# Up and gate products of a ternary FFN: two by two blocks by seven products in place of eight

### Which function is being tuned?

```python
x = layernorm(u + (butterfly(u @ W_b_rank @ W_b_state) @ W_c_rank @ W_c_model + D_vec * u))
def ternary_quant(w):
    scale = mean(abs(w)) + 1e-8
    return clip(round(w / scale), -1, 1) * scale      # W_up, W_gate: 8192 x 2048, W_down: 2048 x 8192
hidden = silu(x @ wu.T) * (x @ wg.T)
out = layernorm(x + hidden @ wd.T)
```

### What was edited?

Two hidden chunks by 1,024 tokens by 2,048 features are taken as a two by two block product: weight blocks B11, B12, B22, B21 of 128 by 1,024 (half a chunk each), token and feature halves of x in x11, x12, x22 and four sums of them (xs1 to xs4), which VectorE makes in the first stage. For each of the 64 groups of two chunks TensorE makes 7 products of 8 matmuls, where it made 64 matmuls. VectorE makes four differences of ternary blocks (t1 to t4) and two additions of results for each group; ScalarE makes three PSUM copies. In the gate stage ScalarE makes the first quantising pass of B11, and VectorE then does min and max in one pass. Loads are pieces of 0.5 MB, three buffers for the weights to be quantised and six for the sums; the sums come at fixed places of ScalarE's program, four pieces a group and one more in some. The stores of z go over SyncE's queue, six of them in groups 4 to 9. The two gate chunks that were kept from the sums are loaded again.

```diff
+            def product(bank, x, w, fresh):
+                for c in range(8):
+                    mm = e.matmul(bank[:], w[:, 128 * c:128 * (c + 1)], x[:, HALF * c:HALF * (c + 1)],
+                                  start=(fresh and c == 0), stop=(c == 7), skip_group_check=True)
+                mm.then_inc(t_p, 1)
...
-                        mm = e.matmul(pp[:, 512 * h:512 * (h + 1)], tern[n % 3][:, 128 * c:128 * (c + 1)],
-                                      s_fm[:, T * c + 512 * h:T * c + 512 * (h + 1)],
-                                      start=(c == 0), stop=(c == DC - 1))
+                e.wait_ge(v_q, q_idx(g, B11) + 1)
+                product(ba, x11, blk[r["b11"]], True)
+                e.wait_ge(v_t, v_t_t1(g))
+                product(bd, xs1, blk[r["t1"]], True)
+                e.wait_ge(a_cp, 3 * g + 1)
+                e.wait_ge(v_t, v_t_t2(g))
+                product(ba, xs2, blk[r["t2"]], False)
+                e.wait_ge(v_q, q_idx(g, B21) + 1)
+                product(bb, x12, blk[r["b21"]], False)
...
+                e.wait_ge(a_cp, 3 * g + 3)
+                e.wait_ge(v_t, v_t_t3(g))
+                product(ba, xs3, blk[r["b12"]], False)
+                product(bc, xs4, blk[r["b22"]], False)
+                e.wait_ge(v_add, 2 * g + 1)
+                e.wait_ge(v_t, v_t_t4(g))
+                product(ba, x22, blk[r["t2"]], False)
...
+            for g in range(4, 2 * G):
+                for p in (B12, B11, B22, B21):
+                    load_piece(q_idx(g, p), half_of(*piece_of(g, p)))
+                if 4 <= g < 10:
+                    store_z(g - 4)
...
+            for g in range(2 * G):
+                ba, bb, bc, bd = pb[4 * (g % 2):4 * (g % 2) + 4]
+                e.wait_ge(t_p, 7 * g + 1)
+                e.copy(out=bb[:], in_=ba[:]).then_inc(a_cp, 1)
+                if g >= G and g < 2 * G - 1:
+                    i = load_of(q_idx(g + 1, B11))
+                    e.wait_ge(d_q[i % 3], 16 * (i // 3 + 1))
+                    e.wait_ge(v_t, v_t_t1(g))
+                    e.activation(out=blk[roles[g + 1]["b11"]][:].bitcast(I16), in_=stq[i % 3][:], func=AF.Copy,
+                                 scale=col(1, 0)).then_inc(a_qa, 1)
+                sums(g, 0)
+                e.wait_ge(t_p, 7 * g + 2)
+                if g:
+                    e.wait_ge(v_add, 2 * g)
+                e.copy(out=p5c[:], in_=bd[:]).then_inc(a_cp, 1)
+                sums(g, 1)
+                e.wait_ge(t_p, 7 * g + 3)
+                e.copy(out=bc[:], in_=ba[:]).then_inc(a_cp, 1)
+                sums(g, 2)
...
+                quant(g + 1, B12)
+                quant(g + 1, B11)
+                t1(g + 1)
+                if g != G - 1:
+                    t4(g)
+                gate_11(g)
+                quant(g + 1, B22)
+                add_22(g)
+                t2(g + 1)
+                gate_22(g)
+                t3(g + 1)
+                add_12(g)
+                quant(g + 1, B21)
+                gate_12(g)
...
+                e.tensor_tensor(out=part(xs1), in0=q21, in1=part(x22), op=ALU.add).then_inc(v_cmb, 1)
+                e.tensor_tensor(out=part(xs3), in0=part(x11), in1=q21, op=ALU.subtract).then_inc(v_cmb, 1)
...
+                e.tensor_tensor(out=part(xs2), in0=part(xs1), in1=part(x11), op=ALU.subtract).then_inc(v_cmb, 1)
...
+                e.tensor_tensor(out=part(xs4), in0=part(x12), in1=part(xs2), op=ALU.subtract).then_inc(v_cmb, 1)
```

More of the change, by code:

```diff
@@ L48, in build_core @@
     d_q = [sem(f"d_q{i}") for i in range(3)]
-    d_s = [sem(f"d_s{i}") for i in range(4)]
+    d_s = [sem(f"d_s{i}") for i in range(6)]
     d_st = [sem(f"d_st{t}") for t in range(TT)]
@@ L99, in build_core @@
         rb = [s.enter_context(nc.sbuf_tensor(f"rb{i}", [64, 128], BF16)) for i in range(2)]
-        s.enter_context(nc.sbuf_tensor("pad", [128, 2432 + CH], F32))
-        junk = s.enter_context(nc.sbuf_tensor("junk", [128, CH], BF16))
+        with ExitStack() as s2:
+            junk = s2.enter_context(nc.sbuf_tensor("junk", [128, CH], BF16))
+        a21 = [s.enter_context(nc.sbuf_tensor(f"a21_{i}", [128, PC], FP16)) for i in range(2)]
+        ident = s.enter_context(nc.sbuf_tensor("ident_s", [128, 128], F32))
+        identb = s.enter_context(nc.sbuf_tensor("identb", [128, 128], FP16))
+    blk = [EN(nc.sbuf_tensor(f"blk{i}", [128, PC], BF16)) for i in range(7)]
+    stq = [EN(nc.sbuf_tensor(f"stq{i}", [128, PC], F32)) for i in range(3)]
+    sts = [EN(nc.sbuf_tensor(f"sts{i}", [128, PC], F32)) for i in range(2)]
+    p5c = EN(nc.sbuf_tensor("p5c", [128, HALF], F32))
     with ExitStack() as s:
+        z0 = s.enter_context(nc.sbuf_tensor("z0", [128, TT * 512], F32))
+        z1 = s.enter_context(nc.sbuf_tensor("z1", [128, TT * 512], F32))
         z2 = s.enter_context(nc.sbuf_tensor("z2", [128, TT * 512], F32))
-    sts = [EN(nc.sbuf_tensor(f"sts{i}", [128, CH], F32)) for i in range(2)]
-    stq = [EN(nc.sbuf_tensor(f"stq{i}", [128, CH], F32)) for i in range(3)]
-    tern = [EN(nc.sbuf_tensor(f"tern{i}", [128, CH], BF16)) for i in range(3)]
+    x11 = EN(nc.sbuf_tensor("x11", [128, 8 * HALF], FP16))
+    x12 = EN(nc.sbuf_tensor("x12", [128, 8 * HALF], FP16))
     with ExitStack() as s:
@@ L120, in build_core @@
         g2t_s = s.enter_context(nc.sbuf_tensor("g2t_s", [128, 64], F32))
[L121 to L124, removed]
+    x22, xs1, xs2, xs3, xs4 = [EN(nc.sbuf_tensor(f"x{k}", [128, 8 * HALF], FP16))
+                               for k in ("22", "s1", "s2", "s3", "s4")]
     zb = [z0, z1, z2, z3]
@@ L140, in build_core @@
     ps_s = [ps_s0, ps_s1]
-    ps = [EN(nc.psum_tensor(f"ps{i}", [128, T], F32)) for i in range(4)]
+    pb = [EN(nc.psum_tensor(f"pb{i}", [128, HALF], F32)) for i in range(8)]
     def col(m, k):
         return hc[:, 4 * m + k:4 * m + k + 1]
[L148 to L156, removed]
@@ L158, in build_core, with piece_of, q_idx, on_scalar @@
-    stq_chunks = [n for n in range(RES, 3 * EC) if n not in (EC, EC + 1)]
-    gate_buf = [sts[0], sts[1], slot[15], slot[14]]
+    B12, B11, B22, B21 = range(4)
+    def piece_of(g, p):
+        return 2 * g + (p in (B12, B22)), int(p in (B22, B21))
+    def q_idx(g, p):
+        return 4 * g + (p if g else (1, 0, 2, 3)[p])
+    def on_scalar(g, p):
+        return g > G and p == B11
+    def scalar_before(idx):
+        return len([g for g in range(G + 1, 2 * G) if q_idx(g, B11) < idx])
+    def down_idx(n, h):
+        return 256 + 2 * (n - 128) + h
@@ new lines, in half_of, with load_of, quant_src @@
+    def half_of(n, h):
+        return (wu_in, wg_in, wd_in)[n // 64][n % 64][:, PC * h:PC * (h + 1)]
+    def load_of(idx):
+        return idx - 2 * RES
+    def quant_src(g, p):
+        n, h = piece_of(g, p)
+        return slot[n][:, PC * h:PC * (h + 1)] if n < RES else stq[load_of(q_idx(g, p)) % 3][:]
+    roles = [dict(b12=0, b11=1, t1=2, b22=3, t2=4, b21=5, free=6)]
+    for _ in range(2 * G):
+        r = roles[-1]
+        roles.append(dict(b12=r["free"], b11=r["b11"], t1=r["t1"], b22=r["b21"], t2=r["b12"],
+                          b21=r["b22"], free=r["t2"]))
@@ new lines, in v_t_t1, with v_t_t2, v_t_t3, v_t_t4 @@
+    def v_t_t1(g):
+        return 1 if g == 0 else 4 * g + (g == G)
+    def v_t_t2(g):
+        return 4 * g + 2
+    def v_t_t3(g):
+        return 4 * g + 3
+    def v_t_t4(g):
+        return 4 * g + (4 if g in (G - 1, 2 * G - 1) else 5)
+    def tern_down(n, h):
+        last = roles[2 * G - 1]
+        if n >= 188:
+            return ternx[n - 188][:, PC * h:PC * (h + 1)]
+        return blk[last[("free", "b11", "t1", "b21", "b12", "b22")[(2 * (n - 128) + h) % 6]]][:]
+    def mm_done(n):
+        b, g = (n - 128) // 16, n % 16
+        return (t_bt, 8 * (b + 1)) if g == 15 else (t_mm, n - 127 - b)
@@ L169, in sum_next @@
     def sum_next(j):
-        later = [i for i in range(j + 1, 2 * EC) if sum_buf(i) == sum_buf(j)]
+        later = [i for i in range(j + 1, 4 * EC) if sum_buf(i) == sum_buf(j)]
         return later[0] if later else None
     def sum_src(j):
[L174 to L187, removed]
+        return half_of(EC + j // 2, j % 2)
     def sum_chunk(i):
@@ L227, in load_z, with store_z, load_piece @@
                             in_=z_scr[:, :, 512 * n:512 * (n + 1)].rearrange("t p x -> p t x")).then_inc(d_z[n], 16)
[L229 to L238, removed]
+            e.wait_ge(v_st, len(vec) + 3)
+            e.wait_ge(a_wst, len(sca) + 4)
+            e.wait_ge(t_y, 4 * TT)
+            e.wait_ge(t_sT, 2 * TT)
+            e.wait_ge(t_r, TT)
+            e.wait_ge(v_z, 4 * TT)
+            def store_z(t):
+                e.dma_start(out=z_scr[t], in_=slot[8 + t][:]).then_inc(d_st[t], 16)
+            def load_piece(idx, src):
+                i = load_of(idx)
+                if i >= 3:
+                    e.wait_ge(v_q, idx - 2)
+                e.dma_start(out=stq[i % 3][:], in_=src).then_inc(d_q[i % 3], 16)
+            store_z(7)
+            store_z(6)
```

(158 more changed lines are left out.)

165 lines of the change are left out of this document (84 added, 81 removed).

### What did one profiled run look like?

How to read it: one execution, slowest core, us unless ns; L and a number is a source line. 1 busy time by engine, 2 the same in 40 slices (tenths; PEclk the granted TensorE clock), 3 DMA queues, 4 the chain that set the end, 5 groups by cost and what they waited for, 6 DMA issues and landing times.

```text
span 1579.1 us, 17172 instructions; the slowest of 8 cores (1575.6 to 1579.1 us)
## 1 busy us (share of the span) xinstructions
PE 1417.6 (90%) x6584; PEld 659.9 (42%) x6625; DVE 625.6 (40%) x706; ACT 485.0 (31%) x530; POOL 48.8 (3%) x49
## 2 busy tenths in 40 slices
PE   6433219999999999999999999999999999999997
PEld 3322104444444444444444444444444444444443
DVE  2754534322332232234444444444422432533345
ACT  2665533544544445423333333330011000000105
POOL 1222100000000000000000000000000000000000
PEclk9666559999999999999999999999999999999999
DMA  9999998899999999859999999994545544444635
GB/s 296 335 337 332 340 307 270 287 333 329 329 329 330 325 341 329 286 185 339 332 330 334 334 331 337 326 322 151 196 162 210 193 154 160 151 145 158 213 134 213
DMA packets 62307, 428.14 MB, mean 271 GB/s; under 512 B 6529, under 2 KB 6529, under 8 KB 11409
## 3 DMA queue, kind: packets, MB, share of 16 engines
q1 hardware_dynamic: 42320, 282.61, 52.5%
q10 hardware_dynamic: 18754, 136.04, 26.4%
q0 software_dynamic: 1152, 8.39, 1.3%
HBM read 410.23 MB, written 16.78 MB: 270 GB/s over the span
## 4 chain that ended last, share of the span: by engine, by line
PE 85%; DMA 9%; DVE 2%; ACT 2%; issue 1%; SPq 0%; ACTq 0%; DVEq 0%
PE ps L420 56%; PE ps L429 26%; DMA slot<-w_up 4%; DMA slot<-u 3%; PE ps_u L350 1%; DMA dv_s<-d_vec 1%; ACT ost L573 1%; ACT slot L468 1%; DVE bnst L647 1%; PE ps_r L361 0%; PE ps_u L292 0%; DVE acc_u L630 0%; PE ps_f L321 0%; DVE z L703 0%; DVE slot L643 0%
## 5 line engine op out<-in xcount | busy, mean ns | idle before, releaser
L420 PE MATMUL ps<-s_fm,tern 128*128 128x512 f16 x4096 | 885.4, 379 | 0.0
L420 PEld LDWEIGHTS ps<-s_fm,tern 128*128 128x128 bf16 x4096 | 401.0, 98 | 483.9 <-issue 1.8
L694 DVE TENSOR_SCALAR tern<-stq,hc 128x2048 int16<-128x2048 f32 x178 | 229.1, 1287 | 743.1 <-PE ps L420 500.6
L429 PE MATMUL ps<-tern,hid 128*128 128x512 bf16 x1881 | 412.3, 379 | 2.1
L429 PEld LDWEIGHTS ps<-tern,hid 128*128 128x128 bf16 x1920 | 187.9, 98 | 226.5
L525 ACT ACTIVATE sts<-sts 128x2048 f32<-128x2048 f32 x96 | 183.2, 1909 | 257.9 <-DMA sts<-w_down 247.7
L563 ACT ACTIVATE z<-z,nmr,rstd 128x512 f32<-128x512 f32 x32 | 23.0, 800 | 404.2 <-DMA z<-z_scr 404.2
L697 DVE TENSOR_SCALAR tern<-tern 128x2048 bf16<-128x2048 int16 (+2 forms) x191 | 130.9, 686 | 20.7 <-DVE tern L694 0.5
L549 ACT ACTIVATE hid<-ps,hc 128x1024 bf16<-128x1024 f32 x64 | 71.2, 1115 | 203.7 <-PE ps L420 200.0
L350 PE MATMUL ps_u<-ident_s,slot 128*128 128x128 f32 x128 | 30.5, 417 | 74.0 <-DMA slot<-u 65.7
L468 ACT ACTIVATE slot<-slot 128x2048 f32<-128x2048 f32 x37 | 70.5, 1911 | 51.4 <-DMA slot<-w_up 51.2
(11 more groups left out here) (87 smaller groups left out, 300.3 us busy)
## 6 DMA issues: line engine op xcount, KB each, us to landing
sts<-w_down ACTq DMA_DIRECT2D x64, 1024.0 KB, 9.6
stq<-w_down SPq DMA_DIRECT2D x64, 1024.0 KB, 4.8
slot<-w_up SPq DMA_DIRECT2D x63, 1024.0 KB, 23.1
stq<-w_gate SPq DMA_DIRECT2D x62, 1024.0 KB, 9.7
stq<-w_up SPq DMA_DIRECT2D x56, 1024.0 KB, 13.8
sts<-w_gate ACTq DMA_DIRECT2D x34, 1024.0 KB, 18.6
slot<-w_gate ACTq DMA_DIRECT2D x30, 1024.0 KB, 19.9
slot<-u SPq DMA_DIRECT2D x8, 1024.0 KB, 28.4
```

The costliest lines, as they stand in the source:

```text
L420: mm = e.matmul(pp[:, 512 * h:512 * (h + 1)], tern[n % 3][:, 128 * c:128 * (c + 1)], s_fm[:, T * c + 512 * h:T * c + 512 * (h + 1)], start ...
L429: mm = e.matmul(ps[t // 2][:, 512 * (t % 2):512 * (t % 2 + 1)], hid[:, T * (4 * g + k) + 128 * t:T * (4 * g + k) + 128 * (t + 1)], tern_of ...
L694: e.tensor_scalar(out=steps, in0=src[:, lo:hi], scalar1=col(m, 0), scalar2=1.0, op0=ALU.mult, op1=ALU.min).then_inc(v_qa, 1)
```

### How fast was the old version?

| what | value |
|---|---|
| time, median of three | 1576.38 us |
| the profiled execution: its own time | 1580.62 us |
| its span, slowest core (all cores) | 1579.1 us (1575.6 to 1579.1) |
| mean granted clock of TensorE, all cores | 0.948 to 0.952 |
| busy: TensorE | 1417.6 us (90%) |
| busy: VectorE, ScalarE | 625.6 us (40%), 485.0 us (31%) |
| bytes moved | 428.14 MB, mean 271 GB/s |
| chain that ended last: TensorE, DMA | 85%, 9% |

### Faster or slower?

The edit cost 10.4% of the run time.

The changed kernel took 1744.76 us (median of four; the kernel before 1576.51 us on the same chip). One of the four executions was in a slower state of the chip (1811.68 us, one die at granted clocks of about 0.81), and the ratios of this document are taken without such executions: 1.1038 times as long, 95% interval 1.0957 to 1.1120. The kernel was forecast at 1526 us and came out about 164 us slower than before.

A forecast was written before the change was run, and what follows sets the result against it. DMA was expected to set the up and gate stages at 825 us, 60 us fewer than 885.4; with 5 us for late handovers and 5 us for x sums and first-group start, 1576.4 - 60 + 5 + 5 gave about 1526 us, range 1496 to 1556.

The forecast's parts named there:

- The limit of TensorE: Up and gate stages: 3,584 matmuls instead of 4,096, about 775 us instead of 885.4, at most 111 us less.
- The rate of the loads: Up and gate stages: 268 MB over the queues at 328 to 332 GB/s takes 808 to 818 us.
- What a late load holds: Up and gate stages: sums now stand between ScalarE's PSUM copies, so a late load holds TensorE; some loss, within 825 us.
- smaller buffers: Up and gate stages: some loss from them, taking the 808 to 818 us of loads to 825 us.
- VectorE: Gate stage: 10.7 to 13.2 us a group before gaps, fitting tightly at the low end; 5 us added for late handovers.
- First stage: Sums of x in the first stage and the slower start of the first group add about 5 us.
- The way to the other side: Differences at 1.28 us, gate stage 448 us, loads 300 GB/s, up stage 443 us: kernel 1591 us; chance of slower 0.07.

### Why was the prediction wrong?

**The limit of TensorE, right.** I counted 512 matmuls fewer at 0.216 us, 111 us at most. With the loads for ScalarE's sums of absolute values left out, every other instruction still in place, the kernel ran in 1533 us, 43 us less than before, and its two stages in 833 to 842 us, where 885 us were before and 775 us were counted. So the seven products gained time in this kernel only where half of its loads were gone.

**The rate of the loads, the step that failed.** I put the two stages at 825 us because "at 328 to 332 GB/s this is 808 to 818 us"; they took 1061 us. I had taken the rate of the kernel before, with its 1 MB loads, for the rate of the loads after. The change makes them 0.5 MB loads of rows of 4,096 bytes, 8,192 apart. In the up stage the DMA engines of the slowest core were busy for 0.97 of the time and moved 267 GB/s: 275 GB/s at full share (the rate divided by the share), against 331 before (328 at 0.99). The same pieces laid out contiguously gave 315 GB/s at 0.99 and took the kernel from 1.1038 to 1.0507 times the time before. The main cause of the measured outcome is thus the loads, which came slower than before and late, ahead of work that TensorE waits for: leaving out those of the sums takes the kernel from 1.1038 to 0.973 times the time before (1532.92 over 1575.53, one execution), about 206 us, and the 8,192-byte stride alone accounts for 84 us. The size costs less, as far as the rates tell: contiguous half pieces ran at 318 GB/s at full share; no run changed the size alone with stride and buffers kept. The kernel before, with its loads cut into the same strided halves but both issued one behind the other into its 1 MB buffers, moved 306 to 314 GB/s and lost 32 us. In the changed kernel neither exchanging the halves of odd chunks in memory (1.1092) nor loading both halves of a row in turn (1.1131) helped, so how the memory or the DMA engines lose the time on strided rows was not found.

An estimate from these rows splits the 236 us by which the stages passed the forecast. At full share the queues moved 275 GB/s in the up stage and 297 in the gate stage (255 at 0.86); 134 MB a stage then take 488 and 452 us, some 125 us more than I counted. The other 38 and 83 us of the 526 and 535 us are time in which the queues were not full. The split is rough, as strided pieces gave only 214 GB/s at full share (158 at 0.74) in the gate stage without the sums' loads.

The Trainium skill, in "DMA: Bandwidth & Descriptors", section "Measured (HBM→SBUF, 128 partitions, SWDGE, issued from GpSimd)", has the rule to batch loads to 1 MiB or more. This case agrees in direction: 0.5 MB contiguous pieces ran at 318 GB/s at full share, 1 MB ones, with larger buffers, at 331; but the stride cost more. The same page, section "Latency and other measured facts", reports copies between HBM tensors that fall from 207 GB/s where the rows of a tile start 512 KiB apart to 103 where they start 4 MiB apart, and advises to pad the pitch or to lay tiles out contiguously. A contiguous layout helped here at a pitch of 8 KiB (84 us); that its inferred cause, streams that meet in the same memory channels, acts at this pitch no run here shows.

**What a late load holds, right in kind for the gate stage only, and far too small.** I wrote that a late load holds TensorE because sums now stand between PSUM copies, and gave "smaller buffers" about 10 us. TensorE was idle for 206 us of the two stages. In the up stage the path was another one than I named: VectorE stood 188.4 us for the pieces of W_up that it quantises, with three 0.5 MB buffers, and TensorE 82.2 us for the addition of results that comes behind in VectorE's program; ScalarE stood only 10.0 us for its sums. In the gate stage the path was the one I named: ScalarE stood 210.8 us for loads to be summed, with only two 0.5 MB buffers and 6.5 us from issue to landing, and TensorE 102.8 us for the copies that came behind. Four buffers, with the sixth product made from another sum of x to free the room, cut the time by 16 us with the strided rows (1.1038 to 1.0939, intervals that touch) and by 22 us with contiguous ones (1.0507 to 1.0370), which is still slower than before. They moved the wait rather than ended it: with strided rows ScalarE then stood 45.1 us for the piece that it quantises itself, also ahead of a copy. So late loads act through several fixed places in one program, and freeing one of them shows the next.

**The clock, missing from the sum.** Before, TensorE never rested in the two stages and ran at 1.00. Now it waited for copies and additions 67 times in the 64 groups. In a stretch of the gate stage with idle gaps of 2.04 and 3.63 us, the two lots of 8 matmuls between the gaps took 2.49 and 3.01 us and the 16 behind the second 6.49 us, where the 16 after those took 3.62 us, and the granted clocks are 0.89 to 0.95 in the stages. This is 81 us: 855 busy us where 3,584 matmuls at 0.216 us take 774. On average every idle microsecond cost about 0.4 us more.

**VectorE, right.** I gave it 10.7 to 13.2 us a gate group. Three first passes of 749 ns, four second passes of 427, four differences of about 685, two additions of about 695 and four evictions of 745 are 11.1 us, below the 12.1 us of the matmuls. The Trainium skill, "VectorE: DVE Perf Modes", section "The perf-mode tier table (the rule you actually need)", gives 1224 ns for 2,048 bf16 elements a partition of a two-tensor operation. The trace agrees: 681 to 692 ns for 1,024, somewhat more than half.

**First stage, right enough.** I added about 5 us for it and the start of the first group; on the eight cores the first matmul of the up stage came at 237 to 239 us, where it came at 238 to 242 before, so the term was not needed.

**The way to the other side, too mild.** I named loads at 300 GB/s with slow differences as the path to 1591 us. The differences were fast, the loads 267 GB/s, and the result 150 us beyond it. Bytes over a rate would not have given the rest even with the right rate: by the estimate above the queues were not full for 121 of the 1061 us, mostly in the gate stage, where a late load, the copies behind it and the lower clock set the time.

### What carries over to other kernels?

A rate read from a trace holds for the loads that the trace has: when cutting loads in two, keep each part contiguous in memory and count the rate anew. Where DMA engines are already busy for 0.99 of the time, look at the loads before the matmuls, and keep waits for background loads from standing in an engine's program ahead of work that TensorE needs. Price idle time of a full-clock TensorE above its length, here by about 0.4 us for each microsecond.

### What did the runs show of the hardware that was not expected?

- Rows of 4,096 bytes, 8,192 apart: 275 GB/s at full share in the up stage of the changed kernel (slowest core; 266 to 299 GB/s at 0.97 to 0.98 over the eight), 214 (158 at 0.74) in its gate stage without the sums' loads, but 320 (314 at 0.98) when the kernel before loads both halves one behind the other; contiguous 4,096-byte rows 318.
- ScalarE copies 128x512 f32 from PSUM to PSUM in 0.57 us, and quantises 128x1024 f32 to int16 in 1.15 us, where VectorE takes 0.75.
- In a stretch with idle gaps of 2.04 and 3.63 us, the two lots of 8 matmuls between them took 2.49 and 3.01 us, and the 16 behind the second ran at the 1.2 GHz level, 0.41 us each; the 16 that followed without a gap took 0.23 us each.
